# The engines' programs of an adaLN/FFN kernel in one stream, without blocks

## The edit

The block object is dropped. The five decorated functions become plain functions, and are called one after the other at the end of the kernel, each with its engine. Their bodies, and so each engine's instructions and semaphores, stay as they are. What is no longer emitted: the branch of each engine from the opening to its program, its branch from there to the end, and the closing barrier.

```diff
-        block = ctx.enter_context(nc.Block())
-
-        @block.sync
-        def _(sp):
+        def sync_program(sp):
...
-        @block.gpsimd
-        def _(pool):
+        def gpsimd_program(pool):
...
-        @block.scalar
-        def _(act):
+        def scalar_program(act):
...
-        @block.vector
-        def _(dve):
+        def vector_program(dve):
...
-        @block.tensor
-        def _(pe):
+        def tensor_program(pe):
...
+        sync_program(nc.sync)
+        gpsimd_program(nc.gpsimd)
+        scalar_program(nc.scalar)
+        vector_program(nc.vector)
+        tensor_program(nc.tensor)
```

## The computation

```python
def cond(x, language_ids, W, Wr, A, B):          # SCALING = 2, E = 8, R = 16
    base = einsum('btd,od->bto', x, W)
    logits = einsum('btd,ed->bte', x, Wr) + 5.0 * one_hot(language_ids)[:, None, :]
    topw, topi = top_k(logits, 2)
    gates = sum(one_hot(topi, E) * softmax(topw)[..., None], axis=-2)
    h = einsum('btd,erd->bter', x, A)
    return base + 2.0 * einsum('bter,bte,eor->bto', h, gates, B)

def ffn(x, W_base, b_base, W_router, A, B):
    base = x @ W_base.T + b_base
    # router, top 2, softmax, LoRA as above, without the language bias
    return base + lora

out = x + ffn(cond(x, itok, ...), ...)
```

## Baseline

| what | value |
|---|---|
| time, median of 3 runs | 73.62 us (73.45, 73.62, 75.78) |
| time of the profiled execution | 73.65 us |
| its span in the trace | 71.9 us |
| TensorE (PE) busy | 68.2 us, 95% of the span |
| VectorE (DVE) busy | 51.1 us, 71% |
| ScalarE (ACT) busy | 32.8 us, 46% |
| GpSimd (POOL) busy | 10.9 us, 15% |
| chain that ended last, by engine | PE 91%, DMA 4%, ACT 1%, issue 0% |
| first pieces of that chain | load of s from 0.74 us for 2.66 us, then ScalarE's cast from 3.42 us for 0.53 us |
| granted TensorE clock | full in each of 40 slices |

### Profiler output for the unedited kernel

One profiled execution on the slowest core, in us unless ns is written; L12 is line 12 of the kernel. 1 busy time (PEld: TensorE's weight loads), 2 busy tenths in 40 slices (PEclk: granted clock), 3 DMA queues, 4 the chain that ended last, 5 costly groups with the idle time before them and its releaser, 6 DMA issues.

```text
span 71.9 us, 1122 instructions
## 1 busy us (share of the span) xinstructions
PE 68.2 (95%) x399; PEld 59.3 (83%) x399; DVE 51.1 (71%) x127; ACT 32.8 (46%) x59; POOL 10.9 (15%) x15
## 2 busy tenths in 40 slices
PE   5989999999999999999999999999999999999950
PEld 2268999999999999999888878977888888888940
DVE  0070779479999999999999864695979342089920
ACT  5254675589989992694545035030033170000050
POOL 4000000000000000000000029950000599200000
PEclk9999999999999999999999999999999999999999
DMA  0999999970000000000000000000000000009875
GB/s 8 301 267 392 399 400 425 433 302 23 0 0 0 0 5 0 0 0 9 0 0 0 0 0 0 0 5 0 0 0 0 0 9 0 0 0 374 324 290 180
DMA packets 3173, 7.45 MB, mean 104 GB/s; under 512 B 608, under 2 KB 992, under 8 KB 2912
## 3 DMA queue, kind: packets, MB, share of 16 engines
q1 hardware_dynamic: 3168, 7.38, 27.4%
HBM read 5.28 MB, written 2.10 MB: 103 GB/s over the span
## 4 chain that ended last, share of the span: by engine, by line
PE 91%; DMA 4%; ACT 1%; issue 0%
PE ps L507 25%; PE ps L509 24%; PE ps L508 24%; PE ps L625 5%; PE ps L629 4%; PE ps L628 4%; DMA s<-in_s 4%; PE ps L595 2%; PE ps L605 2%; ACT s_h L256 1%; PE ps L607 1%; ACT xt L316 1%
## 5 line engine op out<-in xcount | busy, mean ns | idle before, releaser
L196 POOL TENSOR_TENSOR xt<-xt,s 128x512 f32<-128x512 f32 x8 | 10.1, 1291 | 50.1 <-DVE gated L406 50.1
L331 DVE TENSOR_TENSOR s_l<-s,s_h 128x1024 fp32r<-128x1024 f32 (+5 forms) x11 | 10.0, 932 | 3.1 <-ACT s_h L256 3.0
L252 ACT COPY s<-ps 128x512 f32<-128x512 f32 x8 | 4.7, 587 | 15.0 <-PE ps L509 15.0
L507 PE MATMUL ps<-cw,xt_h 128*128 128x272 f32 x32 | 9.3, 289 | 0.0
L508 PE MATMUL ps<-cw,xt_h 128*128 128x272 f32 x32 | 9.2, 288 | 0.0
L509 PE MATMUL ps<-cw,xt_l 128*128 128x272 f32 x32 | 9.2, 287 | 0.0
L421 DVE SCALAR_TENSOR_TENSOR xt<-ps,bias,xt 128x512 f32<-128x512 f32 x7 | 5.0, 748 | 3.4 <-PE ps L509 3.4
L256 ACT CAST s_h<-s 128x256 fp32r<-128x256 f32 (+4 forms) x7 | 4.5, 668 | 4.0 <-DMA s<-in_s 3.9
L508 PEld LDWEIGHTS ps<-cw,xt_h 128*128 128x128 f32 x32 | 6.0, 189 | 0.0
L507 PEld LDWEIGHTS ps<-cw,xt_h 128*128 128x128 f32 x32 | 6.0, 188 | 0.0
L509 PEld LDWEIGHTS ps<-cw,xt_l 128*128 128x128 f32 x32 | 6.0, 188 | 0.0
(11 more groups left out here) (121 smaller groups left out, 170.6 us busy)
## 6 DMA issues: line engine op xcount, KB each, us to landing
xt<-in_xt SPq DMA_DIRECT2D x2, 1024.0 KB, 9.5
out<-xt SPq DMA_DIRECT2D x7, 256.0 KB, 2.0
s<-in_s SPq DMA_DIRECT2D x2, 516.0 KB, 6.0
m2b<-in_m2b SPq DMA_DIRECT2D x1, 512.0 KB, 7.2
s<-in_s SPq DMA_DIRECT2D x1, 324.0 KB, 4.7
m<-in_m SPq DMA_DIRECT2D x1, 272.0 KB, 7.4
s<-in_s SPq DMA_DIRECT2D x1, 260.0 KB, 2.7
s<-in_s SPq DMA_DIRECT2D x1, 256.0 KB, 2.8
```

The costliest lines, as they stand in the source:

```text
L196: nc.gpsimd.tensor_tensor(result[:, h, j, :], result[:, h, j, :], terms[:, n, :], ALU.add).then_inc(x_plus, 1)
L252: nc.scalar.copy(terms[:, n, :], ps[:, bank, :]).then_inc(term_out, 1)
L331: return nc.vector.tensor_tensor(out, whole, hi.bitcast(f32), ALU.subtract)
L507: nc.tensor.matmul(out, lhs[0], rhs[0], start=start, stop=False, skip_group_check=again)
```

## A guess before measuring

The prediction took the body as bound by TensorE, busy for 95% of the span and untouched, with savings only at start and end: 73.62 - 0.15 - 0.4, about 73.05 us, range 72.35 to 73.7 us.

## On the chip

Faster: a run takes 1.2% less time than it did.

| | before | after |
|---|---|---|
| time, median of 22 executions each | 73.94 us | 73.03 us |
| ratio after to before | | 0.9882, 95% interval [0.9857, 0.9908] |
| time of the profiled execution | 73.65 us | 73.07 us |
| its span, to hundredths | 71.86 us | 71.76 us |
| time outside the span, of these two | 1.79 us | 1.31 us |

The change makes the kernel 1.2% faster, about 0.87 us by the ratio. A few executions of every kernel here take up to 2.5 us longer than the rest; the ratios, and the medians of the experiments, leave them out. (With the span to one decimal, as in the table before, the time outside it came out as 1.75 us.)

A forecast was written before the change was run, and what follows sets the result against it.

The forecast's parts named there:

- The start: Before the first load: dropping the branch to the programs saves 0.1 to 0.2 us of a 0.29 us gap, taken as 0.15.
- The end: After the last store: dropping SyncE's branch and the closing barrier saves 0.4 us, out of two pieces of 2.0 us together.
- The feared other side: Branches and barrier cost next to nothing, and the stream of five programs is fetched worse by another 0.29 us: 73.9 us.

## Looking back

### Why the prediction came out right, and where its sum was wrong

**The main cause.** The gain of 0.87 us (ratio 0.9882; the medians are 73.94 and 73.03 us) comes mainly from the closing barrier, and more than half of it from one effect: the barrier held GpSimd until the last store had landed. The time outside the traced span is larger when GpSimd ends with the stores than when SyncE alone does, about 1.9 us against 1.3 us. The reading that fits is that behind an engine's last instruction some time still passes until the execution is over, and more of it on GpSimd. GpSimd's work ended at 61.5 us; without the barrier its tail is long over when SyncE, which has to wait for the stores, begins its shorter one. With the barrier GpSimd's tail begins behind the release. Four measurements show it by the time outside the span. It is 1.80 us in the kernel before and 1.32 us after the change. With the barrier alone put back it is 1.82 us and the whole time is back (ratio to before 1.0008, interval 0.996 to 1.0057). With the branches alone kept it is 1.37 us. With no barrier, and GpSimd alone made to wait for the stores, it is 1.86 us.

**The pieces.** Inside the span 0.35 us went. In the kernel before, 0.37 us pass from SyncE's seeing the last store, at 71.49 us, by its drain, the gathering on GpSimd and the release, to the last event at 71.86 us. In the kernel after, SyncE's wait for the stores is the last event and 0.02 us are left. With the barrier alone put back it is 0.28 us, so about 0.26 us of the 0.35 us is the barrier's own course and about 0.09 us SyncE's branch ahead of it. Outside the span, 1.80 - 1.32 = 0.48 us. Together 0.83 us, against 0.87 measured.

**The start, forecast at 0.15 us, gave nothing.** This is a step that failed. The prediction took a part of the 0.29 us between GpSimd's last constant fill and the programs' start for the branch. The trace after shows the same gap, and the first load at 0.74 us in both. All of it belongs to the meeting of the engines, which stays. A bound by a gap isn't an estimate: here the true share was zero.

**The end, forecast at 0.4 us, gave 0.83.** The place was right and the size was half. The prediction put the landing of the last store at 71.6 to 71.9 us and so at most 0.3 us of the span behind it; SyncE saw it at 71.49 us, and 0.37 us stood behind. It gave no cause for the time outside the span and took a part of a tail of 2 us for the barrier and SyncE's branch. What it had not seen is that the barrier moves the other engines' ends, so that it costs more than it lasts: 0.26 us of it can be seen, and 0.48 us came outside the span.

**That the sum met the time was luck.** The forecast gain was 0.55 us and the measured one 0.87. The start was 0.15 us too much and the end 0.43 us too little, so the errors made up for each other only in part. The rest came from the time that the sum set out from: 73.62 us, the median of three executions, where 22 have 73.94 us. From 73.94 us the two terms as forecast give 73.39 us, not the 73.05 us that met the measured 73.03. By the terms as measured the sum is 73.94 - 0 - 0.83 = 73.11 us.

**The branches.** The feared other side, a worse fetch of the longer stream that costs another 0.29 us, didn't come: the first load starts at 0.74 us in both. Nor did the branches themselves cost much. The one that the trace holds, SyncE's behind the last store, cost about 0.09 us: 0.15 us pass from its start to SyncE's drain, against 0.06 us from the start of a plain wait to the drain with the barrier alone put back. The Trainium skill, in "Runtime: NRT & Kernel Launch", section "Instruction fetch mechanics", says that a taken branch out of the fetched window forces a fetch before the engine goes on. Whether SyncE's branch leaves that window isn't shown; with the branches kept and the barrier's instructions taken out, the time outside the span was 1.37 us against 1.32, so a stall of the size of the gain doesn't show here.

**What stands behind the programs.** The Trainium skill, in "Runtime: NRT & Kernel Launch", section "The ~15µs preamble/postamble breakdown", tells of a wait for all engines and of semaphore resets on each engine after the kernel. That agrees with a time set by the engine that ends latest; the trace holds none of these instructions, and what GpSimd does in its longer tail stays open. That the latest end counts fits every run: GpSimd's last event ends at 71.77 us in the kernel before and at 71.99 us with the barrier put back; plus 1.86 us, that gives 73.63 and 73.85 us, and 73.65 and 73.86 us were measured. It is a reading of five edits, not seen in a trace. An order in which the engines hand over to one another could give the same numbers. So could a cost of the added instructions on GpSimd, whenever they run, since each run in which GpSimd was late also had one or more of them.

### What to carry to other kernels

A closing barrier can cost more than the time that its instructions take. Here they took 0.26 us, and another 0.48 us stood outside the span, which fits with an engine, done long ago, being held until the last store had landed. Let the one engine that must wait for the stores wait alone, and let the others, GpSimd above all, run out as early as they can. Beside the span of a profile, compare the time that lies outside it: for one kernel it was steady within about 0.1 us here, and it showed 0.48 us that no row of the trace does. And before a sum is called right, set its forecast gain beside the measured one: a starting time from three executions was 0.32 us off here.

### What was unexpected

- The time outside the span depends on which engine ends late: 1.32 us with SyncE alone, 1.56 us with ScalarE, VectorE and TensorE as late as SyncE, 1.86 us with GpSimd as late as SyncE.
- A wait of 17 ns on GpSimd, with no work behind it, brought back 0.54 us outside the span.
- Dropping the block moved nothing at the start: the first load is issued at 0.74 us with and without it, and of the ten branches that were to go the trace of the kernel before holds only SyncE's at the end, worth about 0.09 us.
